# A 5x5 depthwise convolution on TensorE: one of its five tap rows moved to VectorE

## What was changed

In this mixer alone, TensorE does 3 x 2 matmuls per group and leaves out the fifth row of taps. VectorE makes that row's sum over its five columns: three passes over 128 partitions x 512 elements of the padded image (the partition halves hold neighbouring columns), into one of three buffers `row_taps`. TensorE adds the sum to the lower half of the bank with one matmul of 512 columns by the projection, ahead of the group's last convolution matmul. VectorE makes the first three sums before the loop over the groups, and the sum for group g + 3 after the adds of group g.

```diff
+            row_taps = sb("row_taps", [P, 3, 512], F32, r)
...
             pairs = {2: 2, 4: 3, 6: 3}[st]
+            tall = {2: 2, 4: 2, 6: 3}[st]
...
-                for n in range(pairs * pairs):
-                    px, py = divmod(n, pairs)
-                    m = nc.tensor.matmul(bank[g % 3][:, :], weights(b, px, py), window(b, 8 * t, 8, px, py), start=(n == 0), stop=(n == pairs * pairs - 1))
+                for n in range(pairs * tall):
+                    px, py = divmod(n, tall)
+                    if st == 4 and n == pairs * tall - 1:
+                        pe.wait_ge(S("s4_row_taps"), g + 1)
+                        nc.tensor.matmul(bank[g % 3][0:C, :], W[4, "proj"], row_taps[:, g % 3, :], start=False, stop=False)
+                    m = nc.tensor.matmul(bank[g % 3][:, :], weights(b, px, py), window(b, 8 * t, 8, px, py), start=(n == 0), stop=(n == pairs * tall - 1))
...
                 low(g)
                 up(g)
+                if ahead is not None:
+                    ahead(g)
...
-            conv_vector(v, link, 4, between)
+            def last_row(g):
+
+                t, b = divmod(g, 2)
+                v.wait_ge(S("img_low"), at(4, "img_low") + min(8, t + 2))
+                v.wait_ge(S("img_up"), at(4, "img_up") + min(8, t + 2))
+                out = row_taps[:, g % 3, :]
+                o3 = out.rearrange("p (r w) -> p r w", w=IMG)
+                for px in range(3):
+                    i = img(4)[:, b, 8 * t + 4:8 * t + 12, 2 * px:2 * px + IMG]
+                    tap = W[4, "dwc"][:, 2 * (3 * px + 2):2 * (3 * px + 2) + 1]
+                    if px == 0:
+                        m = v.tensor_scalar(o3, i, tap, None, ALU.mult)
+                    else:
+                        m = v.scalar_tensor_tensor(o3, i, tap, o3, ALU.mult, ALU.add)
+                    if px < 2:
+                        link(m)
+                m.then_inc(S("s4_row_taps"), 1)
+
+            v.wait_ge(S("img_zero"), at(4, "img_zero") + 1)
+            for g in range(3):
+                last_row(g)
+            conv_vector(v, link, 4, between, ahead=lambda g: last_row(g + 3) if g + 3 < 16 else None)
```

More of the change, by code:

```diff
@@ L859, in conv_scalar, with conv_vector @@
                 ln_root(a, st + 1, n)
-        def conv_vector(v, link, st, between=None, after=None):
+        def conv_vector(v, link, st, between=None, after=None, ahead=None):
             count = at(st, "conv_add")
```

## What the kernel has to compute

```python
q, k, v = split(qkv_w @ x + qkv_b)                  # 64 channels each
attn = normed_linear_attention(q, k, v) * norm_w
dw = conv5x5_depthwise(v.reshape(B, 64, 64, 64), dwc_w, padding="SAME") + dwc_b
y = attn + dw
x = x + proj_w @ y + proj_b
```

## Baseline

| what | value |
|---|---|
| median of three runs | 2855.97 us (2855.76 to 2872.43) |
| the profiled execution's own time | 2869.01 us |
| its span | 2867.3 us |
| TensorE (PE) busy | 1401.2 us, 49% |
| VectorE (DVE) busy | 1478.8 us, 52% |
| ScalarE (ACT) busy | 641.5 us, 22% |
| convolution matmuls (L817) on the chain that ended last | 9% |

### Its profile

One profiled execution on the slowest core, in us unless ns is written; L12 is line 12 of the kernel. 1 busy time (PEld: TensorE's weight loads), 2 busy tenths in 40 slices (PEclk: granted clock), 3 DMA queues, 4 the chain that ended last, 5 costly groups with the idle time before them and its releaser, 6 DMA issues.

```text
span 2867.3 us, 20292 instructions
## 1 busy us (share of the span) xinstructions
PE 1401.2 (49%) x6550; PEld 653.3 (23%) x6550; DVE 1478.8 (52%) x2306; ACT 641.5 (22%) x1115; POOL 811.6 (28%) x870
## 2 busy tenths in 40 slices
PE   1022112898878100000000001198997899979889
PEld 0021112684235000000000000023454222224432
DVE  7999999535655222111111111656414655557566
ACT  1010000114611000000000100263203566640033
POOL 2000000673010777777777776200000000000000
PEclk8555555557988555555555555599997999989989
DMA  9920000000000621111111110001000000000000
GB/s 227 205 44 0 0 0 15 11 14 11 1 22 4 13 70 16 16 19 16 19 16 19 16 19 12 3 1 23 0 1 0 4 1 1 1 7 0 1 1 30
DMA packets 63830, 62.96 MB, mean 22 GB/s; under 512 B 42736, under 2 KB 60800, under 8 KB 62208
## 3 DMA queue, kind: packets, MB, share of 16 engines
q1 hardware_dynamic: 37728, 52.14, 8.7%
q0 software_dynamic: 26016, 9.69, 3.3%
HBM read 21.66 MB, written 40.11 MB: 22 GB/s over the span
## 4 chain that ended last, share of the span: by engine, by line
PE 39%; DVE 26%; POOL 18%; issue 9%; DMA 2%; ACT 2%; POOLq 0%; DVEq 0%; ACTq 0%; SPq 0%
POOL rows L1737 13%; DVE keys L1991 11%; PE bank L817 9%; PE bank L510 8%; PE bank L547 7%; PE bank L450 3%; PE bank L418 2%; POOL tok_end L1742 2%; POOL scratch_start L1717 2%; DMA rows<-scratch_row,idx_ring 2%; PE bank L532 2%; DVE x_pair L1327 2%; PE bank L960 1%; PE bank L969 1%; PE bank L543 1%
## 5 line engine op out<-in xcount | busy, mean ns | idle before, releaser
L1737 POOL DMA_INDIRECT rows<-scratch_row,idx_ring x512 | 501.7, 980 | 162.8 <-issue 158.5
L1376 PE MATMUL bank<-ident,last 128*20 128x128 f32 x3 | 0.8, 406 | 810.9 <-DVEq L1596 810.9
L740 DVE TENSOR_TENSOR hid<-hid,bank 128x512 f32<-128x512 f32 (+1 forms) x320 | 273.1, 895 | 229.9 <-PE bank L532 228.7
L1991 DVE TENSOR_TENSOR keys<-keys 128x1024 f32<-128x1024 f32 (+1 forms) x388 | 353.6, 953 | 7.5
L614 ACT ACTIVATE hid<-bank,weights_odd 128x512 f32<-128x512 f32 x448 | 280.9, 684 | 185.3 <-PE bank L510 183.5
L510 PE MATMUL bank<-wide,weights_odd 64*128 64x512 f32 x896 | 267.8, 678 | 89.1 <-ACT hid L614 88.4
L1869 POOL DMA_INDIRECT keys<-scratch_sorted,weights_odd x128 | 125.0, 977 | 542.2 <-DVEq L2044 499.9
L1555 DVE TENSOR_TENSOR z<-rows,a_dst_e 128x64 f32<-128x64 f32 x34 | 10.1, 296 | 509.3 <-DMA rows<-scratch_row,idx_ring 509.3
L547 PE MATMUL bank<-hid,weights_odd 128*64 128x512 f32 x896 | 243.7, 624 | 0.5 <-DVE hid L740 0.5
L817 PE MATMUL bank<-wide,weights_even 128*128 128x512 f32 x416 | 185.2, 600 | 1.5 <-issue 1.5
L1376 PEld LDWEIGHTS bank<-ident,last 128*20 128x20 f32 x3 | 0.3, 112 | 811.4 <-DVEq L1596 811.4
(11 more groups left out here) (415 smaller groups left out, 2192.1 us busy)
## 6 DMA issues: line engine op xcount, KB each, us to landing
scratch_sums<-wide SPq DMA_DIRECT2D x12, 2048.0 KB, 72.6
rows<-scratch_row,idx_ring POOLq DMA_INDIRECT x544, 2.4
scratch_sums<-sums_out SPq DMA_DIRECT2D x34, 192.0 KB, 1.8
scratch_start<-wide SPq DMA_DIRECT2D x2, 2048.0 KB, 16.8
a_dst_e<-scratch_start SPq DMA_DIRECT2D x1, 4096.0 KB, 12.7
keys<-scratch_sorted,weights_odd POOLq DMA_INDIRECT x136, 2.7
x_pair<-in_x SPq DMA_DIRECT2D x1, 2048.0 KB, 8.0
edge_i<-in_L_ffn_edge_index SPq DMA_DIRECT2D x1, 2048.0 KB, 13.3
```

Of the source, the lines that this page charges most:

```text
L740: v.tensor_tensor(blocks, blocks, bank[4 + b][:, :].unsqueeze(1).broadcast_to([P, KS, 512]), ALU.mult).then_inc(S("scaled"), 1)
L1737: g.indirect_dma_start(out=rows[:, b, c, :], out_offset=None, in_=row_d[:, :], in_offset=at(idx_ring[:, b, c:c + 1])).then_inc(s_gath[b], 16)
L1991: m = v.tensor_tensor(o, p, q, op)
```

## On the chip

New time over old: 0.9934, so faster.

| | before | after |
|---|---|---|
| median of nine runs | 2862.59 us (2855.76 to 2872.43) | 2846.53 us (2837.52 to 2851.84) |
| profiled execution's own time | 2869.01 us | 2846.53 us |
| its span | 2867.3 us | 2844.8 us |
| convolution stretch | 135.40 us | 119.13 us |

The ratio is 0.9934, 95% interval 0.9918 to 0.9950: 0.66% faster, 14 to 24 us. The median of before rests on nine runs here; the three of the page before gave 2855.97. So the kernel before, which the forecast started from, is itself 6.6 us slower here.

What follows compares the result with a forecast made beforehand. The prediction took TensorE to bound the attention mixer's convolution: -27.7 us for matmuls removed and +3.1 us for the starting stall give -24.6 us, so 2831.5 us, range 2821 to 2847.

Steps and rivals of the forecast that it cites:

- 0.865 and 27.7: Attention mixer's convolution: one matmul costs about 0.865 us; two fewer per group in 16 groups save 27.7 us in all.
- the late first sum: Convolution start: relu passes end at 2009.87, first row is ready near 2011.8, TensorE wants it at 2008.7; stall about 3 us.
- That TensorE bounds and VectorE has room: Attention mixer's convolution: TensorE bounds it; in most groups VectorE's 5.6 to 6.3 us stand against TensorE's new 6.05.
- The forecast of 1.95 us per sum: VectorE's added work per group: one multiply about 0.35 us and two multiply-adds at about 0.77 us.
- the heavy group: Group at 2037 with both kinds of feature work: VectorE needs some 8.7 us; three banks and three row buffers absorb the lag.
- The price of the extra matmul: Each convolution group: one added matmul with as many columns, costed like the others at about 0.865 us.
- The clock: the rival: Half-clock phase of 60 us in the convolution costs 30 us, kernel about 2861 us; no separate chance given.
- The sum: Whole kernel: 27.7 us saved by fewer matmuls, 3.1 us lost at the start, together -24.6 us.
- Behind the convolution: The part after this mixer's convolution: nothing is changed.

## Review

### Why the prediction came out right in direction and too large in size

The main cause of the gain, shown: TensorE sets the pace of this mixer's convolution, and the change takes two f32 matmuls of 0.863 us, net, out of each of its 16 groups, 27.6 us (the prediction had 0.865 and 27.7). With the late first sum and the narrow weights, the two side costs told below, both taken away, the convolution stretch went from 135.40 to 107.76 us, 27.6 less, and the whole kernel to 0.988 of before. As changed, the stretch took 119.13 us, 16.3 less, and the kernel 0.66% less time.

**That TensorE bounds and VectorE has room: right.** Its 16 row sums take 1.97 us each, 32 us of added work. With these sums left out altogether the stretch took 113.24 us, and with all of them kept but the first one made early also 113.24. The forecast of 1.95 us per sum came out although its parts did not: the multiply took 0.48 us and not 0.35, the two multiply-adds 1.46 from start to start and not 1.54. That the three buffers absorb the heavy group also held: VectorE's adds came late there and TensorE waited for nothing. The room is smaller than was forecast, though. In the three groups behind the heavy one VectorE took 6.4 to 6.5 us each, where 6.3 was forecast as the most, so it was slower there than the 6.03 us of TensorE without the side costs; what saved it is that these groups are few. With both side costs taken away, the tightest bank was free 2.5 us before TensorE needed it.

**The late first sum: right in place and size.** About 3 us were forecast, since the sum stands behind four relu passes; TensorE waited 2.93 us. What the wait brought with it, a lower clock, is told below; with the first sum made early the stretch fell by 5.9 us, to 113.24.

**The price of the extra matmul: the term that was mis-sized.** It was counted like its neighbours, by its 512 columns. But it loads 64 weight columns between matmuls that load 128, and the loads no longer run ahead of the matmuls at both changes. The trace of the changed kernel, with the weight loads (PEld; idle before in brackets):

```profile
2022.82 0.19 PEld L822 LDWEIGHTS bank<-wide,weights_even 128*128 128x128 f32 x1 [0.25 <-issue]
2023.76 0.19 PEld L821 LDWEIGHTS bank<-row_taps,weights_even 128*64 128x64 f32 x2 [0.76 <-issue]
2023.77 1.07 PE L821 MATMUL bank<-row_taps,weights_even 128*64 128x512 f32 x2
2024.77 0.30 PEld L822 LDWEIGHTS bank<-wide,weights_even 128*128 128x128 f32 x2 [0.81 <-issue]
```

The load of the narrow weights starts at 2023.76, together with its matmul at 2023.77, instead of 0.43 us ahead of it, and so does the next wide load. A group took 6.37 us. With 128 weight columns, half of them zeros, and the whole bank written, it took 6.03, so the change of width costs 0.34 us per group and 5.4 us in all. With TensorE's wait for the row sum moved to the group's start it took 6.38 us, and with no wait at all and the matmul reading another tensor 6.37: neither was the cause. The Trainium skill, page "TensorEngine Tiling (Array Packing)", section "Key Properties", says that changing the tiling mode, not just the tile, drains TensorE. The traces agree, with loads that start together with their matmul at both changes, if a 64-column weight block is taken as another mode; that a drain is what costs the 0.34 us is not shown by itself.

**The clock: the rival was real in kind, small in size.** The prediction feared half clock for 60 us, 30 us lost. In the profiled execution of the changed kernel the granted clock was 1.00 when TensorE fell idle at 2011.6, fell during the wait (0.66 in the mean from 2013 to 2015), was 0.50 (1.2 instead of 2.4 GHz) from 2015 to 2019 and 1.00 again from 2021 on; the slower records cost 2.9 us. In the five traces in which TensorE had no wait in or just ahead of this convolution, other than the 1.2 to 1.5 us ahead of its first matmul, the clock was 1.00 all through it. Of the three with a longer one, the 2.93 us and one of 9.10 us came with half clock, each with 2.9 us of slower records; one of 3.29 us, in the kernel with 128 weight columns, did not. So the dip came only with such a wait, but not with each. How often it comes in the timed runs was not measured.

**The sum.** Forecast: -27.7 + 3.1 = -24.6 us. In the trace: -27.6 + 2.9 (wait) + 2.9 (clock) + 5.4 (width) = -16.4, against 16.3 measured in the stretch and 18.9 for the whole kernel (0.66% of 2862.59; interval 14 to 24). The forecast gain lies just outside that interval. The time itself, 2846.53 us, is 15 us above the forecast of 2831.5 and only 0.5 us inside the top of its range, 2847: about 8.5 us of the miss are the gain that was too small, and 6.6 that the kernel before came out slower over nine runs than in the three that the forecast started from. That the range held owes something to luck.

**Behind the convolution** the prediction expected nothing. The attention that follows took 51.9 and 52.0 us in two traces of the kernel before, and from 45.1 to 51.0 in six traces with a shorter convolution, with higher granted clocks where it was short: over its first 45 us 0.66 in both traces of before, 0.81 and 0.77 in the two shortest (45.1 and 46.0 us), 0.64 to 0.66 in the others. The instructions are the same. This may be a few microseconds of gain or chance; it stays open.

### What to carry to other kernels

Where one engine sets the pace of a stretch, moving work to an engine with gaps gains what the records say, but check the first piece: work put into gaps also has to be ready once before the loop has any gaps, and the cure is its place in the program. Then compare the work of the helping engine with the new pace of the one that it relieves, group by group: here it was slower in four groups, and only the buffers hid that. Cost an added matmul by its neighbours too: one with narrower weights in a stream of wide ones cost 0.34 us more than one padded with zeros to the stream's shape. And look for such an added cost in the steady pitch, not in the waits; here the list of waits showed only the 2.9 us.

### What the runs showed of the hardware that was not expected

- A 64-column weight block between 128-column ones costs 0.34 us for the two changes (f32, 512 columns of data, granted clock 1.00); the same matmul with 128 columns costs 0.86 us like its neighbours.
- Idling of about 3 us at full clock was followed by half clock in one execution (2.93 us) and not in another (3.29 us, a kernel alike but for the weight padding); 9.1 us of idling was, and the clock fell while TensorE was still idle (0.50 from 2005 on, the first matmul at 2009.37).
- Outside the changed stretch, two traces of one unchanged program differed by 6 us in the part ahead of it (234.45 and 240.53 us), with a mean granted clock of 0.81 and 0.78 there: more than either side cost of this study. Terms of this size are read from the stretch that a change touches, and not from the whole time.
